# Gathering the edges of three hops in dense tiles, with border tiles visited twice by tables

## The chip, the cores and the metric

The kernel runs on one core of one Trainium2 chip. The metric is the device time of one execution in microseconds. The kernel before took 8714.15 us in the median of three runs (8712.95 to 8715.98).

## The reference

A graph of 6250 nodes with 128 features and 206250 directed edges goes through two layers. Layer 0 adds up weighed neighbour rows and applies a two-layer net and a layer norm. Layer 1 makes three hops, and each needs a softmax over the edges of every head node:

```python
for _ in range(N_HOPS):
    h = agg[head]
    t = agg[tail]
    right = jnp.tanh(rel * t @ k_w)
    att = jnp.sum((h @ q_w) * right, axis=1)
    e = jnp.exp(att - seg_max[head])
    w = e / seg_sum[head]
    summed = jax.ops.segment_sum(w[:, None] * rel * t, head, num_segments=n)
    agg = summed / jnp.maximum(cnt, 1.0)[:, None]
    agg = agg / jnp.maximum(norm, 1e-12)
    out = out + agg + entity_emb
```

`head` is `dst` and `tail` is `src`; `rel` is the row of a table of 64 edge types.

## The kernel before, in words

Edges are sorted by head node. 128 head nodes make a section (49 of them, `z.sections`), 128 edges a tile, four tiles a group. In the hops every section's edges are padded up to whole tiles, so that a tile belongs to one section: 1664 slot tiles (`z.slot_tiles`), 416 groups (`z.slot_groups`). Layer 0 works on 1664 tiles too and sorts beside it; a stage between the layers runs the net, fetches the sorted words by 13 indirect DMAs, and fills the tables of the hops: for each slot tile the 128 tail nodes (`slot_others`), the place of its section in the transposed queries (`at_column`) and in the accumulator (`slot_wide`), and a row that marks a section's first tile (`parted`). Places without an edge get a filler row and a relation out of range.

A hop is one block in which each engine runs its own step function once for each of the 416 groups, in a loop unrolled eight times (`marked_pipeline`, lines 196 to 208); a lag tells how many groups a part stands behind the step's number. Semaphores tie the engines together.

- GpSimd (`pool_rows`, lines 690 to 722, the gather is line 695) gathers the 128 tail rows of a tile by one indirect DMA, four to a group, into a ring of 8 groups (`tails`). The first 8 groups are written out, the rest is a loop. It waits for the product of the group 8 back, for a copy of the indices, and for the transposes of the group 4 back.
- VectorE (`vector_hop`) makes the product of relation and tail rows (`product`, line 1936, one instruction of 128x512 for a group, out of the relations' bank), updates the accumulator tile by tile (`update`, line 1928) at places that it loads into registers for two groups at a time (`load_two_groups`, line 736), keeps the running minimum of the attention (`running`, line 1952; `falling`, lines 1960 to 1963), and makes the masked minimum of each tile (`least`, line 1943). In hop 0 it also writes the one-hot types and masks (`types`, lines 1969 and 1970). The order of a step is written out by hand: in hop 0 product, types, running, falling, update, least; in hops 1 and 2 product, update, falling, least, running.
- TensorE (`tensor_hop`) transposes the products (line 2023), multiplies by k_w (line 2017), forms the attention (line 2002), transposes the weights (line 2011) and sums (line 2032); in hop 0 it also looks up the relations (lines 1993 and 1994).
- ScalarE (`scalar_hop`) copies between banks and SBUF, takes tanh and exponents (line 2081), and copies the indices for GpSimd (`scalar_idx`, line 731).
- SyncE (`sync_hop`) brings each tile's queries (line 1912) and, in hops 1 and 2, the relations kept by hop 0 (line 1906).

A wait of a step on a count is a sequencer's instruction (line 122) or rides on the next instruction; in the loop the count is a register that is raised once a step (line 178).

## Time and profile before

| what | value |
|---|---|
| median of three runs | 8714.15 us (8712.95 to 8715.98) |
| the profiled execution, span from first to last instruction | 8712.3 us |
| mean granted TensorE clock | 0.929 |
| busy: TensorE / VectorE / ScalarE / GpSimd | 82% / 75% / 70% / 73% |
| gathers of the hops, line 695 | 4992, 4715.5 us busy |
| gathers of layer 0, line 695 | 1664, 1597.8 us busy |

The profile lists one execution. Busy time of an engine leaves out what its sequencer does: register sums, register loads, waits and the issue of DMAs. Idle time in front of an instruction is put down to what released it; "issue" means that nothing in the profile was waited for. The hops lie at 2284 to 4420, 4420 to 6552 and 6552 to 8681 us.

### The profile page before, as it was taken

What the parts mean: (1) busy time and instruction counts of PE and PEld (TensorE: products, weight loads), DVE (VectorE), ACT (ScalarE), POOL (GpSimd) and SP (SyncE); (2) the same over time, 40 slices, a digit from 0 to 9 for tenths busy, and PEclk for the clock granted to TensorE, in tenths of its full rate; (3) what the DMA queues carried; (4) which work ended last, traced back from release to release, by engine and by line L of the source; (5) the groups of instructions that cost most, each with busy time, mean ns of one, the idle gap of its engine ahead of it and who ended that gap; (6) DMA issues with size and microseconds to landing.
All of it is one profiled execution on the core that took longest, in us unless ns stands there. A gap on an engine that the chain in (4) does not pass through costs nothing. (4 is left out here: it accounts for less than half of the span.)

```text
span 8712.3 us, 204897 instructions
## 1 busy us (share of the span) xinstructions
PE 7124.9 (82%) x47127; PEld 5387.3 (62%) x47127; DVE 6509.2 (75%) x27899; ACT 6085.7 (70%) x15921; POOL 6383.2 (73%) x6731
## 2 busy tenths in 40 slices
PE   5777777777799999999978888888877888888885
PEld 4555555555577777777756666666655666666664
DVE  7888888887687777777766666666676666666667
ACT  3888888888677666666656666666666666666665
POOL 5777777777677777777757777777766777777774
PEclk7778777777899999999989999999999999999998
DMA  3222222222487777777756666666656666666664
GB/s 87 54 54 54 54 54 54 54 53 53 149 242 239 235 236 237 235 236 235 237 165 183 184 184 184 184 183 185 184 150 187 184 183 184 183 185 184 183 184 126
DMA packets 1179568, 1398.54 MB, mean 161 GB/s; under 512 B 215099, under 2 KB 882524, under 8 KB 1179020
## 3 DMA queue, kind: packets, MB, share of 16 engines
q1 hardware_dynamic: 963382, 949.73, 34.7%
q0 software_dynamic: 215440, 443.43, 20.8%
q10 hardware_dynamic: 480, 2.48, 0.1%
q8 instruction: 88, 1.44, 0.1%
q14 instruction: 178, 1.46, 0.1%
HBM read 884.72 MB, written 182.91 MB: 123 GB/s over the span
## 5 line engine op out<-in xcount | busy, mean ns | idle before, releaser
L695 POOL DMA_INDIRECT tails<-node_rows,idx x4992 | 4715.5, 945 | 1647.4 <-issue 1477.3
L2081 ACT ACTIVATE weight<-att,low 128x128 f32<-128x128 f32 x4992 | 1594.9, 390 | 1344.3 <-DVE low L1952 983.5
L1928 DVE SCALAR_TENSOR_TENSOR acc<-acc,fade,banks 128x129 f32 x4992 | 1738.0, 348 | 748.4 <-issue 236.6
L695 POOL DMA_INDIRECT l_rows<-in_x_dram,l_idx x1664 | 1597.8, 960 | 507.2 <-issue 480.3
L2032 PE MATMUL banks<-rt,weight_t 128*128 128x129 f32 x9984 | 1571.4, 287 | 246.7 <-DVE acc L1928 215.3
L2032 PEld LDWEIGHTS banks<-rt,weight_t 128*128 128x128 f32 x9984 | 1274.4, 191 | 488.5 <-issue 240.2
L1936 DVE TENSOR_TENSOR rt<-banks,tails 128x512 f32<-128x512 f32 x1248 | 861.5, 690 | 768.3 <-DMA tails<-node_rows,idx 746.9
L2002 PE MATMUL banks<-right,window 128*128 128x128 f32 x9984 | 1327.8, 276 | 0.3
L2017 PE MATMUL banks<-rtt,k_sb 128*128 128x512 f32 x2496 | 1282.6, 596 | 10.5 <-ACT right L2059 10.5
L2002 PEld LDWEIGHTS banks<-right,window 128*128 128x128 f32 x9984 | 1215.2, 192 | 7.0 <-issue 2.3
L2023 PE MATMUL banks<-ident,rt 128*128 128x128 f32 x4992 | 781.0, 279 | 525.0 <-ACT rtt L2064 473.7
L1943 DVE CUSTOM_DVE_ANT_0 att<-banks,agg 128x128 f32<-128x128 f32 x4992 | 1150.7, 287 | 32.1 <-PE banks L2002 30.0
L2023 PEld LDWEIGHTS banks<-ident,rt 128*128 128x128 f32 x4992 | 543.4, 142 | 675.7 <-DVE rt L1936 641.2
L2011 PEld LDWEIGHTS banks<-ident,weight 128*128 128x128 f32 x4992 | 590.3, 141 | 468.9 <-issue 436.4
L1516 PE MATMUL banks<-l_weighed,l_hot 128*128 128x128 f32 x3328 | 658.2, 360 | 241.2 <-issue 178.6
L1516 PEld LDWEIGHTS banks<-l_weighed,l_hot 128*128 128x128 f32 x3328 | 569.7, 259 | 360.8 <-issue 306.2
L1504 ACT ACTIVATE l_weighed<-l_rows,l_weights 128x128 f32<-128x128 f32 x1664 | 531.2, 389 | 361.2 <-DMA l_rows<-in_x_dram,l_idx 353.9
L2011 PE MATMUL banks<-ident,weight 128*128 128x128 f32 x4992 | 771.8, 277 | 3.5 <-ACT weight_t L2054 3.3
L1366 PE MATMUL banks<-in_column,paid 128*64 128x256 f16 x3264 | 567.4, 332 | 246.1 <-ACT in_column L1355 197.8
L2059 ACT ACTIVATE right<-banks 128x512 f32<-128x512 f32 x1248 | 723.2, 579 | 21.6 <-PE banks L2017 21.3
L2054 ACT ACTIVATE weight_t<-banks 128x512 f32<-128x512 f32 x1248 | 724.2, 580 | 2.1 <-PE banks L2011 2.1
L2064 ACT ACTIVATE rtt<-banks 128x512 f32<-128x512 f32 x1248 | 720.9, 578 | 1.5 <-PE banks L2023 1.5
(331 smaller groups left out, 9384.3 us busy)
## 6 DMA issues: line engine op xcount, KB each, us to landing
window<-qt SPq DMA_DIRECT2D x4992, 64.0 KB
agg<-pairs_kept SPq DMA_DIRECT2D x832, 384.0 KB
pairs_kept<-agg SPq DMA_DIRECT2D x416, 384.0 KB
rows_in<-tile_rows SPq DMA_DIRECT2D x208, 512.0 KB
tails<-node_rows,idx POOLq DMA_INDIRECT x4992
l_rows<-in_x_dram,l_idx POOLq DMA_INDIRECT x1664
node_rows<-agg SPq DMA_DIRECT2D x4, 1024.0 KB, 6.0
out_dram<-result SPq DMA_DIRECT2D x3, 1024.0 KB
```

The costliest lines, as they stand in the source:

```text
L695: e.indirect_dma_start(out=rows[:, g, t, :], out_offset=None, in_=of, in_offset=bass.IndirectOffsetOnAxis(ap=idx[:, b, first + t:first + t ...
L1516: mm = s.e.matmul(bank[g2][:, t * P:t * P + P], hot[:, g2, t, :], weighed[:, g2, t, :], start=True, stop=True)
L1928: e.scalar_tensor_tensor(to, to, fade[:, g8, t:t + 1], bank[b_acc + t // 2][:, t % 2 * WIDE:t % 2 * WIDE + WIDE], ALU.mult, ALU.add).then_ ...
L1936: s.e.tensor_tensor(rt[:, g8, :, 0:z.D], of, tails[:, g8, :, :], ALU.mult).then_inc(s_made.h, 1)
L1943: last = s.e.tensor_tensor_reduce(att[:, g2, t, :], bank[b_att][:, t * P:t * P + P], mask_in(g8)[:, t, :], 1.0, START, ALU.add, ALU.min, t ...
L2002: mm = s.e.matmul(bank[b_att][:, t * P:t * P + P], window[:, g4, t, :], right[:, g2, t * P:t * P + P], start=True, stop=True)
L2011: mm = s.e.transpose(bank[b_et][:, t * P:t * P + P], weight[:, g2, t, :], ident[:, :])
L2017: s.e.matmul(bank[b_kw][:, :], k_sb[:, :], rtt[:, s.slot(lag, 2), :], start=True, stop=True).then_inc(s_kw.h, 1)
L2023: mm = s.e.transpose(bank[b_rtt][:, t * P:t * P + P], rt[:, s.slot(lag, RING), t, 0:z.D], ident[:, :])
L2032: mm = s.e.matmul(bank[b_acc + t // 2][:, t % 2 * WIDE:t % 2 * WIDE + WIDE], weight_t[:, s.slot(lag, 2), t, :], rt[:, s.slot(lag, RING), t ...
L2054: s.e.activation(weight_t[:, s.slot(lag, 2), :, :].rearrange("p t d -> p (t d)"), bank[b_et][:, :], ACT.Copy).then_inc(s_ets.h, 1)
L2081: last = s.e.activation(weight[:, g2, t, :], att[:, g2, t, :], ACT.Exp, scale=-1.0, bias=low[:, g8, t + 1:t + 2])
```

## The change

The padded tiles stay as the frame of the hops' loops, now called visits: 416 groups of four visits. The gathers follow dense tiles instead, 128 edges each without regard to sections: 403 groups, 1612 tiles. A dense tile with edges of two sections is visited twice. Four tables, filled between the layers, tell for each visit where its dense tile lies in the ring (`pair_row`), how many gathers must have landed (also in `pair_row`), its section's places (`column_row`, `wide_row`) and whether it begins a section (`begun_by`). The masks hide the edges of another section.

GpSimd's gathers are written out, all 403 groups of a hop, into a ring of 16 groups; the indices are read out of the table without a copy by ScalarE. `drift` is 52, the number of visits more than dense tiles. Two semaphores count the landings of even and odd groups.

```diff
+            def pool_tails(e, rows, of, s_free, s_landed):
+                for g in range(z.dense_groups):
+                    if g >= 2:
+                        e.wait_ge(s_landed[g % 2].h, s_landed[g % 2].at(16 * GROUP * (g // 2)))
+                    if g >= TAILS:
+                        last_visit = (GROUP * (g - TAILS) + GROUP - 1 + z.drift) // GROUP
+                        e.wait_ge(s_free.h, s_free.at(min(last_visit + 1, z.slot_groups)))
+                    for t in range(GROUP):
+                        at = GROUP * g + t
+                        e.indirect_dma_start(out=rows[:, g % TAILS, t, :], out_offset=None, in_=of,
+                                             in_offset=bass.IndirectOffsetOnAxis(ap=dense_others[:, at:at + 1], axis=0)).then_inc(s_landed[g % 2].h, 16)
```

VectorE loads twelve words for two groups ahead of the product: eight places in the ring and four counts of landings. The product is one instruction for each tile.

```diff
+            def load_pair_words(s, e_type, lag, held):
+                if s.i % 2 == 0 and s.live(lag):
+                    _, held[:] = nc.values_load_multi_w_load_instructions(
+                        pair_row[:, bass.ds(s.at(lambda i: PAIR // 2 * (i - lag)), PAIR)], engines=[e_type],
...
                 def product(s, lag):
+                    words = load_pair_words(s, mybir.EngineType.DVE, lag, words_held)
                     if s.live(lag):
-                        g8 = s.slot(lag, RING)
+                        e, g8, places, landed = s.e, s.slot(lag, RING), *words
+                        for r, count in zip(until_landed, landed):
+                            e.reg_alu(r, count, 1, ALU.max)
                         of = bank[b_rel + s.slot(lag, 2)][:, :].rearrange("p (t d) -> p t d", d=z.D)
-                        s.wait_ge((s_rel if first else s_copied, done(lag)), (sp_tail[g8], tail_in))
-                        s.e.tensor_tensor(rt[:, g8, :, 0:z.D], of, tails[:, g8, :, :], ALU.mult).then_inc(s_made.h, 1)
+                        s.wait_ge((s_rel if first else s_copied, done(lag)))
+                        for s_in, r in zip(s_landed, until_landed):
+                            e.wait_ge(s_in.h, r)
+                        for t in range(GROUP):
+                            last = e.tensor_tensor(rt[:, g8, t, 0:z.D], of[:, t, :], tails_flat[:, bass.ds(places[t], z.D)], ALU.mult)
+                        last.then_inc(s_made.h, 1)
```

To make room in SBUF, the weights are written over the attention values (`weight = att`), and `rtt` and `hot_type` move into what the tables leave free. The index copies go from ScalarE:

```diff
-                idx = tensor(ctx, f"idx{hop}", [P, RING // BATCH, BATCH * GROUP], I32)
-                tails = tensor(ctx, f"tails{hop}", [P, RING, GROUP, z.D])
+                tails = tensor(ctx, f"tails{hop}", [P, TAILS, GROUP, z.D])
...
-                weight = tensor(ctx, f"weight{hop}", [P, 2, GROUP, P])
+                weight = att
...
                 def scalar_hop(s):
-                    scalar_idx(s, others, idx, s_made, 2)
...
-                        pool_rows(e, f"hop{hop}", tails, idx, node_rows, s_made, s_rtt, 4)
+                        pool_tails(e, tails, node_rows, s_made, s_landed)
...
-                        first_idx(e, others, idx)
```

In the sort's runs and in the stage between the layers the tables are made in another way. On VectorE's network steps, thirteen fillers of 128x128 and a comparison go; a cleared table, two comparisons and their product over 128x1664, one-hot rows of the dense tiles (13 blocks of 180) and a dozen instructions over 13 columns come. Behind the fetch of the sorted words:

```diff
-                    e.tensor_tensor(tail, tail, filler, ALU.add).then_inc(s_cut.h, 1)
...
-                    e.tensor_scalar(at_column[:, :], at_float[:, :], float(P), -float(P), ALU.mult, ALU.add).then_inc(s_emb.h, 1)
-                    e.tensor_scalar(slot_wide[:, :], at_column[:, :], WIDE / P, None, ALU.mult)
+                    for k, a in enumerate(stretches):
...
+                        e.tensor_copy(pairs[:, :, 0:8], bank[k + 4][H // 2:H // 2 + 1, 0:n].rearrange("o (k w) -> o k w", w=8))
+                        for m, at in ((0, H), (1, H + H // 2)):
+                            e.tensor_copy(pairs[:, :, 8:PAIR].rearrange("o k (h m) -> o k h m", m=2)[:, :, :, m],
...
-                    for b in range(z.sblocks):
-                        mm = e.transpose(bank[b // GROUP][:, b % GROUP * P:b % GROUP * P + P], tail[:, b, :], ident[:, :])
+                    for c, n in dense_bank:
+                        to = bank[c // GROUP][:, c % GROUP * P:c % GROUP * P + n]
+                        whole = c + 1 == z.sblocks
+                        mm = e.matmul(to, tail[:, c, :], tile_hot[:, c, z.drift:z.drift + n], start=True, stop=whole)
+                        if not whole:
+                            mm = e.matmul(to[:, P - z.drift:n], tail[:, c + 1, :], tile_hot[:, c + 1, 0:n - P + z.drift], start=False, stop=True)
```

## Rows read from the trace of the kernel before

**Rows 1.** Stretches of layer 0, hop 0 and hop 1: us busy of each engine, clock.

```profile
core 0: us, PE busy (x) PEld busy (x) DVE busy (x) ACT busy (x) POOL busy (x), PEclk, DMA share, GB/s
300.00:2200.00 1900.00, 1378.86 (x9567) 1048.47 (x9567) 1572.05 (x4797) 1564.94 (x3579) 1442.13 (x1502) 0.77 0.21 54
2600.00:3600.00 1000.00, 985.95 (x6811) 739.19 (x6809) 788.45 (x3803) 696.92 (x1905) 756.21 (x800) 1.00 0.78 236
4700.00:6300.00 1600.00, 1314.35 (x8334) 998.55 (x8334) 1107.76 (x5449) 1087.12 (x3043) 1209.24 (x1283) 1.00 0.65 184
```

**Rows 2.** GpSimd's groups, 4700 to 6300 us: busy, mean ns | idle before, releaser.

```profile
L695 POOL DMA_INDIRECT tails<-node_rows,idx x1283 | 1210.7, 944 | 391.1 <-issue 391.1
```

**Rows 3.** Line 695 in hop 1: duration ns min/median/max, first and last start us.

```profile
L695 POOL DMA_INDIRECT tails<-node_rows,idx x1664: 940/944/997, 4420.5 to 6497.1; - x185
```

**Rows 4.** Line 1936, the product, in hops 0, 1 and 2, columns as before.

```profile
L1936 DVE TENSOR_TENSOR rt<-banks,tails x416: 682/686/693, 2309.8 to 4372.5; 128x512 f32<-128x512 f32 x139
...
L1936 DVE TENSOR_TENSOR rt<-banks,tails x416: 676/691/694, 4443.7 to 6499.6; 128x512 f32<-128x512 f32 x139
...
L1936 DVE TENSOR_TENSOR rt<-banks,tails x416: 677/692/693, 6574.4 to 8631.4; 128x512 f32<-128x512 f32 x139
```

**Rows 5.** VectorE's groups, 4700 to 6300 us, columns as in rows 2.

```profile
L1936 DVE TENSOR_TENSOR rt<-banks,tails 128x512 f32<-128x512 f32 x320 | 221.2, 691 | 266.3 <-DMA tails<-node_rows,idx 266.3
```

**Rows 6.** VectorE's groups, 2600 to 3600 us.

```profile
L1928 DVE SCALAR_TENSOR_TENSOR acc<-acc,fade,banks 128x129 f32 x802 | 279.8, 349 | 153.6 <-issue 74.0
...
L1936 DVE TENSOR_TENSOR rt<-banks,tails 128x512 f32<-128x512 f32 x200 | 137.7, 688 | 44.2 <-DMA tails<-node_rows,idx 43.8
```

**Rows 7.** Timeline, hop 1: start us, us, instruction, [idle before <-releaser].

```profile
5503.35 0.94 POOL L695 DMA_INDIRECT tails<-node_rows,idx  x1 [0.30 <-issue]
...
5504.81 0.23 DVE L1952 TENSOR_TENSOR_SCAN low<-tables,low,tile_low 128x4 f32<-128x4 f32 x1
...
5506.03 0.69 DVE L1936 TENSOR_TENSOR rt<-banks,tails 128x512 f32<-128x512 f32 x1 [0.98 <-DMA tails<-node_rows,idx]
...
5506.93 1.80 DVE L1928 SCALAR_TENSOR_TENSOR acc<-acc,fade,banks 128x129 f32 x4 [0.21 <-issue]
```

**Rows 8.** Timeline of VectorE, hop 0.

```profile
3506.45 0.28 DVE L1943 CUSTOM_DVE_ANT_0 att<-banks,agg 128x128 f32<-128x128 f32 x1
...
3506.66 0.29 DVE L1943 CUSTOM_DVE_ANT_0 att<-banks,agg 128x128 f32<-128x128 f32 x1
...
3507.29 0.69 DVE L1936 TENSOR_TENSOR rt<-banks,tails 128x512 f32<-128x512 f32 x1
3507.89 0.53 DVE L1969 TENSOR_SCALAR agg<-rows_in,row 128x512 bf16<-128x512 bf16 x1
...
3509.11 0.16 DVE L1963 TENSOR_TENSOR fall<-fall,tables 128x4 f32<-128x4 f32 x1
3509.97 1.80 DVE L1928 SCALAR_TENSOR_TENSOR acc<-acc,fade,banks 128x129 f32 x4 [0.70 <-issue]
```

**Rows 9.** Line 1481, a sum of two inputs in layer 0.

```profile
L1481 DVE TENSOR_TENSOR acc<-acc,banks x1664: 268/289/293, 103.5 to 2201.6; 128x128 f32 x185
```

**Rows 10.** Line 736, register loads of VectorE's sequencer (DVEq), whole run.

```profile
L736 DVEq TENSOR_LOAD <-tables x627: 344/599/1950, 2327.4 to 8653.0; - x157
...
L736 DVEq TENSOR_LOAD <-l_at_wide x416: 338/344/370, 103.0 to 2197.9; - x139
```

**Rows 11.** Sequencer's instructions, lines 178 (twice: one step, all), 122 and 1928.

```profile
L178 DVEq FUSED_REGOPS  x1: 46/46/46, 3506.8 to 3506.8; - x1
...
L178 DVEq ALU_OP  x969: 40/40/50, 2341.0 to 8630.6; - x194
...
L122 DVEq EVENT_SEMAPHORE  x4512: 21/21/21, 105.8 to 8633.9; - x197
...
L1928 DVEq FUSED_REGOPS  x4992: 46/46/56, 2332.8 to 8655.9; - x200
```

**Rows 12.** Timeline at the end of the stage between the layers.

```profile
2266.94 1.03 DVE L1767 TENSOR_SCALAR l_rows<-l_rows 128x1664 int32<-128x1664 int32 x1 [6.31 <-DMA l_rows<-slots,tile_row]
...
2270.74 1.89 DVE L1773 TENSOR_TENSOR pay<-pay,l_low_of 128x1664 f32<-128x1664 f32 x1
```

More of the change, by code:

```diff
@@ L739, in load_sections @@
             return values
+        def load_pair_words(s, e_type, lag, held):
+            if s.i % 2 == 0 and s.live(lag):
+                _, held[:] = nc.values_load_multi_w_load_instructions(
+                    pair_row[:, bass.ds(s.at(lambda i: PAIR // 2 * (i - lag)), PAIR)], engines=[e_type],
+                    min_val=0, max_val=1 << 15, skip_runtime_bounds_check_because="places in a ring and counts of transfers")
+            if s.live(lag):
+                first, rest = s.i % 2 * GROUP, 8 + s.i % 2 * 2
+                in_ring = [nc.s_assert_within(place, 0, (TAILS * GROUP - 1) * z.D, skip_runtime_bounds_check_because="a tile's place in the ring")
+                           for place in held[first:first + GROUP]]
+                return in_ring, held[rest:rest + 2]
         def load_two_groups(s, e_type, at_section, most, lag, held):
@@ L1408, in vector_runs @@
-                e.wait_ge(s_ranks.h, 2)
-                e.tensor_copy(region[:, 0:1], bank[b_runs][0:H, 2 * K:2 * K + 1]).then_inc(s_table.h, 1)
-                e.tensor_tensor(section_start[:, :], bank[b_runs][0:H, 2 * K:2 * K + 1], past[:, :], ALU.add)
+                ahead_of_section, edges_ahead = bank[b_runs][0:H, 0:2 * K], bank[b_runs][0:H, 2 * K:2 * K + 1]
+                e.tensor_copy(ahead[:, :, :], ahead_of_section.rearrange("s (k w) -> s k w", w=2)).then_inc(s_table.h, 1)
+                e.tensor_tensor(region[:, :], edges_ahead, row_words[0:H, :], ALU.add).then_inc(s_table.h, 1)
@@ L1444, in tensor_runs @@
                 mm.then_inc(s_places.h, 1)
+                e.wait_ge(s_table.h, 25)
+                e.matmul(bank[b_runs][0:H, 96:99], step_to_next[:, :], of_section_now[:, :], start=True, stop=True).then_inc(s_ranks.h, 1)
             def pool_fetch(e, k):
@@ L1716, in fillers @@
-                    def fillers(a, b):
-                        def step():
-                            for n in range(a, b):
-                                e.scalar_tensor_tensor(filler[:, n, :], column[:, :], limits[:, n:n + 1], column[:, :], ALU.is_ge, ALU.mult)\
-                                    .then_inc(s_cut.h, 1)
-                        return step
+                        e.wait_ge(s_starts.h, 3)
+                        per_tile = bank[6][:, 0:4 * z.sblocks].rearrange("t (b w) -> t b w", w=4)
@@ L1825, in gnn_two_layers @@
                 s.base += node_groups
[L1827 to L1828 removed]
+        for s, n in ((s_half, 3), (s_clear, 3), (s_tables, 3), (s_starts, 4), (s_left, 2), (s_across, 1), (s_marks, 1), (s_moves, 1), (s_places, 1)):
             s.base = n
@@ L1853, in gnn_two_layers @@
                 qt = tensor(ctx, f"qt{hop}", [P, z.NP])
-                idx = tensor(ctx, f"idx{hop}", [P, RING // BATCH, BATCH * GROUP], I32)
-                tails = tensor(ctx, f"tails{hop}", [P, RING, GROUP, z.D])
+                tails = tensor(ctx, f"tails{hop}", [P, TAILS, GROUP, z.D])
+                tails_flat = tails[:, :, :, :].rearrange("p u t d -> p (u t d)")
+                s_landed = [sp_tail[2 * hop], sp_tail[2 * hop + 1]]
+                assert all(s.base == tails_base for s in s_landed)
                 first = hop == 0
@@ L1862, in gnn_two_layers @@
                 pair_in = Ring(0, RING, 16, s_pair[0].base)
-                tail_in = Ring(2 if first else 0, RING, 16 * GROUP, sp_tail[0].base)
                 windows_in = Ring(4 if first else 2, UNROLL, 16 * GROUP, s_win[0].base)
@@ L1866, in gnn_two_layers @@
                 window = tensor(ctx, f"window{hop}", [P, UNROLL, GROUP, P])
-                hot_type = tensor(ctx, f"hot_type{hop}", [P, 2, GROUP, P], BF16) if first else None
+                hot_type = tables[:, spare_at + 2 * BANK:spare_at + 2 * BANK + GROUP * P].bitcast(BF16).rearrange("p (u t q) -> p u t q", u=2, t=GROUP)
                 spare = agg[:, :, :].rearrange("p t d -> p (t d)")
@@ L1875, in mask_in @@
                     return spare[:, place * KEEP + BANK:place * KEEP + KEEP].bitcast(BF16).rearrange("p (t q) -> p t q", t=GROUP)
-                rtt = tensor(ctx, f"rtt{hop}", [P, 2, BANK])
+                rtt = tables[:, spare_at:spare_at + 2 * BANK].rearrange("p (u k) -> p u k", u=2)
                 right = tensor(ctx, f"right{hop}", [P, 2, BANK])
@@ L2212, in _ @@
                         vector_q(e)
-                        marked_pipeline(e, f"hd{hop}", vector_hop, z.slot_groups, deep, base, (row_in, kept_out, tail_in) if first else (tail_in,))
+                        until_landed[:] = [e.alloc_register(f"hop{hop}_landed{n}") for n in range(2)]
+                        marked_pipeline(e, f"hd{hop}", vector_hop, z.slot_groups, deep, base, (row_in, kept_out) if first else ())
+                        for r in until_landed:
+                            e.free_register(r)
                         vector_nodes(e)
```

215 lines of the change are left out of this document (139 added, 76 removed).

## The prediction

> **What bounds the kernel now.** I read the table of stretches first, because the diff touches the three hops and little else. In each hop GpSimd is in a gather three quarters of the time, yet VectorE is busy for only 69 to 79% and TensorE for 82% (hops 1 and 2) or 99% (hop 0) [rows 1]. So I read who waits. GpSimd never waits: in hop 1 it spends 1283 gathers on 1210.7 + 391.1 us, 1.2485 us each, and all idle time is the same 0.30 us behind an instruction [rows 2]. Its 1664 gathers run from 4420.5 to 6497.1, 1.2487 us apart [rows 3], and the products that read them, one for each group of four tiles, keep that pace: 4.970 us a group in hop 0, 4.954 and 4.957 in hops 1 and 2 (last start less first start, by 415) [rows 4]. The gathers are the bound, and 52 fewer of them would free 52 x 1.2487 = 65 us a hop.
>
> The second question is how far behind the next engine is. VectorE's product waits for gathered rows 266.3 us in 320 groups of hop 1 and 44.2 us in 200 groups of hop 0 [rows 5, 6]. Without that wait its step would take (1600 - 266.3) / 320 = 4.17 us in hops 1 and 2 and (1000 - 44.2) / 200 = 4.78 us in hop 0. TensorE in hop 0 is as near: 985.95 / 200 = 4.93 us busy a group [rows 1]. The room is 0.8 us a group in two hops and 0.2 us in the first, and the change spends on exactly this engine.
>
> **The change, part by part.** All durations are of the one profiled execution, whose span is 8712.3 us; the median of the three runs, 8714.15, is 1.9 above it, so the sum on the span stands for the median too.
>
> Gathers: 403 groups instead of 416. GpSimd's floor falls to 1612 x 1.2487 = 2013 us a hop, 4.85 us for each of the 416 groups that every other engine still runs. Writing the gathers out saves no time: waits and register sums of the loop already hide in the 0.30 us [rows 2]. The new wait, group g behind the landing of group g - 2, costs nothing: the gather that starts at 5503.35 and the product that waits for it at 5506.03 are 2.7 us apart [rows 7], and a group takes 5. The ring of 16 lets GpSimd run ahead; a group is freed only 13 groups after its place, so the lead in the middle is about three groups, enough against 2.7 us. If VectorE is slower, GpSimd waits behind it at no cost. SyncE's queue keeps its transfers and its loads of places; nothing is moved past it.
>
> Product: one instruction of 128x512 (0.69 us; the next starts 0.60 after it, at 3507.89 behind 3507.29 [rows 8]) becomes four of 128x128 at places read from registers. A 128x128 sum of two inputs, one of them a bank, took 289 ns [rows 9], and 128x128 instructions that don't wait for each other start 0.21 apart [rows 8], so four occupy about 0.86 us: +0.25 a group. Bounds: 0.15 if they overlap better, 0.55 if they don't overlap at all (4 x 0.289 - 0.60).
>
> Pair load: every second group VectorE's sequencer loads 12 words ahead of the product. The trace has loads of 4 words (344 ns) and of 8 (599 ns) [rows 10], so four more words are 255 ns and I take 0.85 us. Bounds: 0.60, as eight, if the last four are free; 1.0, if it is split into 8 and 4. What such a load does is seen in hop 0: the eight-word load of the update stands behind a short instruction that starts at 3509.11, the update starts at 3509.97 and the engine stands idle for 0.70 us [rows 8]. That is 0.86 us of sequencer for 8 words, 1.11 for 12. To it come in every group two register maxima (40 ns), two more semaphore waits (21 ns) and address arithmetic (46 ns) [rows 11]; with as much again between them as an estimate, 0.3 us. So a step with a load holds the sequencer about 1.4 us, one without about 0.45 (the old wait and address included).
>
> What covers that differs. In hops 1 and 2 the product follows the running minimum, which waits for the minima and takes 0.23 us [rows 7]; the sequencer can't pass it earlier. Cover is some 0.2 us, so 1.2 to 1.3 us show in a step with the load and 0.25 in one without: 0.77 a group. In hop 0 the product follows four minima that wait for nothing in between: the sequencer was at the product's register sum at 3506.8, 0.5 us before the product started [rows 8, 11]. So 1.4 - 0.5 = 0.9 shows every second group, 0.45 a group, and nothing in the other. The old eight-word load stays behind the product, now behind a last 0.29 us instruction; it keeps about its 0.21 us of idle in hop 1 [rows 7], +0.03.
>
> VectorE's step is then 4.17 + 0.25 + 0.77 + 0.03 = 5.22 us in hops 1 and 2 and 4.78 + 0.25 + 0.45 = 5.48 in hop 0, above GpSimd's 4.85 in all three. VectorE becomes the bound, and late next are the transposes of the product and the copies behind them, all with lags of whole steps.
>
> Sum: hop 0 (5.48 - 4.970) x 415 = +212 us, hop 1 (5.22 - 4.954) x 415 = +110, hop 2 +109: +431, that is 8712 + 431 = 9143, and 9140 as the forecast.
>
> Costed at nothing: ScalarE's index copies go (its time is not the bound; the first gather of a hop comes up to a microsecond earlier, which a hop bound by VectorE does not feel). The weights now overwrite the attention values; TensorE's order already has the old weights transposed before new values come, so no wait is added. Buffers moved into the tables' space change no instruction. The tables: the new steps on VectorE in the network stage (a second comparison, a product of both, one-hot tiles, a dozen of 13-column ones, against 13 fillers) lie under the fetch of the sorted words, for which VectorE stood 6.31 us idle at 2266.94; behind that a 1.89 us addition goes, 12 more matmuls and 10 short row copies come, some of them ScalarE's [rows 12]. I take 0, with bounds of -3 and +8 us.
>
> **A page against the row.** The rows price a register load at 75 ns a word for eight [rows 10]. The Trainium skill (Runtime: NRT & Kernel Launch, Instruction fetch mechanics) gives about 200 ns a register even in bulk, there for loads from HBM; by it 12 words would be an estimated 2.4 us, and the sum some 965 us more. The trace disagrees: its row, 599 ns for eight, is of this very instruction out of SBUF.
>
> **Rivals.** First, on the other side: the load hides. If the sequencer could run the load during the waits of the step before, VectorE would stay under 4.85 in hops 1 and 2 and GpSimd's saving would come through: -65 us in each, and in hop 0 at best down to TensorE's 4.93, -17: 8565. Against it stands the 0.70 us of idle time behind the old load in every second step of hop 0 [rows 6, 8]; it decides where the whole addition is below 0.68 us a group. Chance 0.09.
>
> Second, half of it: the last four words free, the short sequencer steps hidden, products overlapping well. Hops 1 and 2 reach GpSimd's 4.85 (-43 each), hop 0 pays about 0.15 + 0.28 (5.21, +100): 8726. Chance 0.08, spread over both signs.
>
> Third, loads that take far longer than the median: the slowest in the trace took 1950 ns [rows 10]. If every pair load did, 1.1 us more for two groups, the steps would be 6.03 and 5.77: +1116 us, 9830. (The Trainium skill's figure in Runtime: NRT & Kernel Launch, Instruction fetch mechanics, would give more still, by an estimate.) Median and typical load speak against it: 0.03.
>
> Fourth, the clock: it is granted at 1.00 in the hops and 0.77 in the first stage [rows 1]. Slower hops leave TensorE idle longer. At 0.77 its 1314.35 / 320 = 4.11 us a group would be 5.33, +0.11 in hops 1 and 2: 9235. Chance 0.03, beside the forecast's own side.
>
> That the change doesn't do what it says can be ruled out only in part: gathers do fall to 1612, but the loop of the other engines stays at 416 groups, so nothing but gathers is saved.
>
> **How the numbers follow.** The forecast, VectorE as the bound, has 0.77; its own range is 8820 (loads at 0.60 us and half of the short steps hidden: 5.28 and 4.94 us a group) to 9350 (split loads, +0.08 a group, and products 0.24 apart, +0.09). The whole range of 8770 to 9350 leaves out the hidden load, most of the second rival and the long loads, together 0.2. A measurement of this kernel can tell 0.2%, 17 us, from no change. Faster: 0.09 and a third of the second rival, 0.12. Within 0.2%: 0.03. Slower: 0.85.
>
> **What would show it.** Right: VectorE's product no longer waits for gathered rows but starts after idle time put down to issue; products four to a group, some 0.21 apart; loads of about 850 ns; GpSimd idle for semaphores, released by the product; starts of the groups about 5.5 us apart in hop 0 and 5.2 in the others. Wrong: GpSimd's idle time stays 0.30 and the groups come every 4.85 us; or the products still wait for DMA; or the load is no longer than 600 ns.

## The result, and the profile after

The changed kernel takes 9325.6 us (median, 9320.1 to 9327.4) where the one before takes 8714.0: 1.070 times as long, 95% interval 1.069 to 1.072. Its profiled execution has a span of 9322.9 us, 610.6 more than before.

Where the time went is seen in the starts of the products, line by line the counterpart of [rows 4]. The product is now line 2040, four instructions a group; the last start is that of a group's fourth, 0.6 us behind its first.

```profile
L2040 DVE TENSOR_TENSOR rt<-banks,tails x1664: 278/282/293, 2319.9 to 4689.3; 128x128 f32<-128x128 f32 x185
...
L2040 DVE TENSOR_TENSOR rt<-banks,tails x1664: 280/282/294, 4759.0 to 6962.7; 128x128 f32<-128x128 f32 x185
...
L2040 DVE TENSOR_TENSOR rt<-banks,tails x1664: 280/282/293, 7037.9 to 9242.8; 128x128 f32<-128x128 f32 x185
```

That is 5.71, 5.31 and 5.31 us a group where it was 4.970, 4.954 and 4.957 [rows 4]: 306 us more in hop 0, 147 in each of the others. The first product of hop 0 starts at 2319.9 instead of 2309.8, another 10. These four make the 610.6; the stretches between the hops are as long as before.

Who is the bound? The stretches of hop 0 and hop 1, and GpSimd's gathers (line 749) in that of hop 1, columns as in [rows 1, 2]:

```profile
core 0: us, PE busy (x) PEld busy (x) DVE busy (x) ACT busy (x) POOL busy (x), PEclk, DMA share, GB/s
2600.00:3600.00 1000.00, 914.96 (x5946) 657.36 (x5944) 720.59 (x3844) 597.07 (x1573) 659.36 (x700) 1.00 0.69 206
4800.00:6400.00 1600.00, 1245.55 (x7801) 957.72 (x7800) 1097.96 (x6001) 1019.21 (x2700) 1128.88 (x1198) 0.96 0.61 172
```

```profile
L749 POOL DMA_INDIRECT tails<-node_rows,tables x1198 | 1129.9, 943 | 471.4 <-issue 359.7 <-DVE rt L2040 111.8
```

Before, GpSimd never waited in hop 1 [rows 2]. Now it waits 111.8 us for the product, that is, for places of the ring to come free. So gathers are no longer the bound, and every engine is less busy than before. VectorE is busy for only 69% of hop 1 and yet sets the pace, by what its sequencer does in between. The groups of VectorE in the same stretch, and the timeline of one step with a load and the beginning of the next:

```profile
L2026 DVE SCALAR_TENSOR_TENSOR acc<-acc,fade,banks 128x129 f32 x1200 | 417.7, 348 | 202.5 <-issue 84.4
...
L2040 DVE TENSOR_TENSOR rt<-banks,tails 128x128 f32<-128x128 f32 x1200 | 265.5, 284 | 234.3 <-DMA tails<-node_rows,tables 201.8 <-issue 17.5
```

```profile
5803.49 0.23 DVE L2057 TENSOR_TENSOR_SCAN low<-tables,low,tile_low 128x4 f32<-128x4 f32 x1 [0.15 <-DVE tile_low L2048]
5805.16 0.89 DVE L2040 TENSOR_TENSOR rt<-banks,tails 128x128 f32<-128x128 f32 x4 [1.45 <-DMA tails<-node_rows,tables]
5806.60 1.79 DVE L2026 SCALAR_TENSOR_TENSOR acc<-acc,fade,banks 128x129 f32 x4 [0.55 <-issue]
...
5809.88 0.28 DVE L2057 TENSOR_TENSOR_SCAN low<-tables,low,tile_low 128x4 f32<-128x4 f32 x1 [0.15 <-DVE tile_low L2048]
5810.20 0.89 DVE L2040 TENSOR_TENSOR rt<-banks,tails 128x128 f32<-128x128 f32 x4
```

In the step with the load the product starts 1.67 us behind the running minimum, in the step without it 0.32. The profile puts the idle time down to the gathered rows, yet GpSimd is waiting for the product, so the rows had long landed. The starts of both lines over hop 1 agree: the last gather that a product can need starts at least some 12 us ahead of it (with the border tiles taken as evenly spread), where 2.7 us were enough before [rows 7]. The profile puts a wait down to the semaphore that came last, and a register load is no such event. What the sequencer did is seen in the loads of hop 1: line 772 is the new pair load of twelve words, line 765 the old one of eight (VectorE's and SyncE's). The last row is line 765 at the end of hop 2, when no pair load is made any more:

```profile
L772 DVEq TENSOR_LOAD <-tables x150: 1065/1143/1261, 4800.5 to 6390.3; - x150
...
L765 DVEq TENSOR_LOAD <-tables x150: 814/818/953, 4802.5 to 6392.3; - x150
...
L765 SPq TENSOR_LOAD <-tables x150: 521/527/537, 4807.2 to 6397.0; - x150
...
L765 DVEq TENSOR_LOAD <-tables x4: 343/600/609, 9246.3 to 9264.0; - x4
```

Two things stand out. The pair load takes 1143 ns, not the 850 of the forecast. And the old load, which nobody touched but for the row of the table that it reads, takes 818 instead of 599 [rows 10], though it is back at 600 once it is alone. SyncE's load of eight words is as it was.

### The profile page after: what moved, and what is told of

It reads as the page before. It is cut to its first block and busy times, and to the rows that moved or that the text cites. A ratio compares the mean times of both kernels' runs of the same rounds, so it can differ in the third digit from the quotient of the medians.

```text
span 9322.9 us, 211621 instructions
## 1 busy us (share of the span) xinstructions
PE 7333.7 (79%) x47184; PEld 5505.1 (59%) x47184; DVE 6765.5 (73%) x31661; ACT 6056.4 (65%) x15292; POOL 6233.7 (67%) x6574
## 5 line engine op out<-in xcount | busy, mean ns | idle before, releaser
L749 POOL DMA_INDIRECT tails<-node_rows,tables x4836 | 4562.1, 943 | 2331.1 <-issue 1390.6
L2186 ACT ACTIVATE att<-att,low 128x128 f32<-128x128 f32 x4992 | 1594.7, 390 | 1365.1 <-DVE low L2057 1261.4
L2040 DVE TENSOR_TENSOR rt<-banks,tails 128x128 f32<-128x128 f32 x4992 | 1103.4, 284 | 917.8 <-DMA tails<-node_rows,tables 722.2
L2122 PE MATMUL banks<-tables,k_sb 128*128 128x512 f32 x2496 | 1376.1, 635 | 10.8 <-ACT right L2164 10.1
L2107 PE MATMUL banks<-right,window 128*128 128x128 f32 x9984 | 1356.7, 279 | 26.7
L2107 PEld LDWEIGHTS banks<-right,window 128*128 128x128 f32 x9984 | 1234.4, 194 | 69.5 <-DVE tile_low L2048 65.1
L2116 PEld LDWEIGHTS banks<-ident,att 128*128 128x128 f32 x4992 | 623.3, 147 | 534.1 <-issue 500.8
L2176 ACT ACTIVATE agg<-banks 128x512 f32<-128x512 f32 x416 | 248.9, 598 | 925.8 <-DVE rt L2040 925.8
L2116 PE MATMUL banks<-ident,att 128*128 128x128 f32 x4992 | 803.4, 285 | 4.9 <-ACT weight_t L2159 4.3
```

The source lines that it names most:

```text
L749: e.indirect_dma_start(out=rows[:, g % TAILS, t, :], out_offset=None, in_=of, in_offset=bass.IndirectOffsetOnAxis(ap=dense_others[:, at:at ...
L2040: last = e.tensor_tensor(rt[:, g8, t, 0:z.D], of[:, t, :], tails_flat[:, bass.ds(places[t], z.D)], ALU.mult)
L2107: mm = s.e.matmul(bank[b_att][:, t * P:t * P + P], window[:, g4, t, :], right[:, g2, t * P:t * P + P], start=True, stop=True)
L2116: mm = s.e.transpose(bank[b_et][:, t * P:t * P + P], weight[:, g2, t, :], ident[:, :])
L2122: s.e.matmul(bank[b_kw][:, :], k_sb[:, :], rtt[:, s.slot(lag, 2), :], start=True, stop=True).then_inc(s_kw.h, 1)
L2186: last = s.e.activation(weight[:, g2, t, :], att[:, g2, t, :], ACT.Exp, scale=-1.0, bias=low[:, g8, t + 1:t + 2])
```

## The experiments

The kernel before was measured again beside each group of runs, at 8712 to 8719 us; ratios are to those. Paces are microseconds a group in hops 0, 1 and 2, from the starts of the first product of the first and the last group.

| run | median us | ratio, 95% interval | paces |
|---|---|---|---|
| before | 8714.0 | 1 | 4.97, 4.95, 4.96 |
| the changed kernel | 9325.6 | 1.0702 (1.0689 to 1.0715) | 5.71, 5.31, 5.31 |
| e1_split | 8719.2 | 1.0007 (0.9997 to 1.0016) | 4.98, 4.95, 4.95 |
| e2_load12 | 8712.8 | 1.0001 (0.9991 to 1.0010) | 4.98, 4.96, 4.96 |
| e3_row0 | 9040.9 | 1.0377 (1.0359 to 1.0394) | 5.45, 5.10, 5.10 |
| e4_ahead | 9075.8 | 1.0420 (1.0402 to 1.0437) | 5.24, 4.98, 5.51 |
| e5_words | 9086.9 | 1.0424 (1.0407 to 1.0441) | 5.44, 5.18, 5.17 |
| e6_row96 | 9028.7 | 1.0359 (1.0341 to 1.0376) | 5.41, 5.10, 5.10 |
| e7_each | 9345.5 | 1.0722 (1.0704 to 1.0740) | 5.69, 5.35, 5.32 |
| e8_ahead0 | 8950.2 | 1.0266 (1.0249 to 1.0283) | 5.17, 4.88, 5.36 |
| e9_pair0 | 8760.5 | 1.0045 (1.0028 to 1.0062) | 5.20, 4.89, 4.88 |
| e10_hop0 | 8737.9 | 1.0028 (1.0017 to 1.0040) | 5.12, 4.89, 4.90 |
| e11_types | 9023.4 | 1.0353 (1.0339 to 1.0367) | 5.19, 4.90, 5.51 |
| e12_both | 8743.0 | 1.0032 (1.0021 to 1.0043) | 5.16, 4.89, 4.89 |

**e1_split: is it the four small products?**

```diff
-                        s.e.tensor_tensor(rt[:, g8, :, 0:z.D], of, tails[:, g8, :, :], ALU.mult).then_inc(s_made.h, 1)
+                        for t in range(GROUP):
+                            last = s.e.tensor_tensor(rt[:, g8, t, 0:z.D], of[:, t, :], tails[:, g8, t, :], ALU.mult)
+                        last.then_inc(s_made.h, 1)
```

> The kernel before with nothing changed but the product, written as four instructions of 128x128 at fixed places. Theory (register loads on VectorE's sequencer cost the time, the split only 0.25 us a group): hop 0 goes from 4.970 to about 5.03 us a group, hops 1 and 2 stay at the gathers' pace of 4.955; 8740 us, between 8715 and 8800. Rival (the many small products are the price): groups of 5.3 us and more in all hops, 9200 us or more.

8719.2 us, no change that can be told: VectorE had the room, in hop 0 too. Alone, the split costs nothing; what it costs where VectorE is the bound, this run does not tell.

**e2_load12: the load alone, a miss.** Twelve words were loaded ahead of the product of the kernel before, and not used.

```diff
+                    if s.i % 2 == 0 and s.live(lag):
+                        nc.values_load_multi_w_load_instructions(
+                            at_column[0:1, bass.ds(s.at(lambda i: 2 * (i - lag)), 12)], engines=[mybir.EngineType.DVE],
...
```

> The kernel before with one load of twelve words ahead of the product in every second step, its words not used, from a table on partition 0. Theory, load of 1.15 us as in the changed kernel: hops 1 and 2 have room (4.17 + 0.55 is below 4.955) and keep their time, hop 0 goes to about 5.15 us a group, 8790 us. If the load out of partition 0 takes 0.85 us, as predicted: 8730 us. Rival (loads cost nothing, the product's register addresses and the gathers do): 8714.

8712.8 us, but the trace has no load on that line: it had been dropped, probably because nothing read its words (e5_words, whose words are read, has it). The run says nothing about loads; e5_words asks again.

**e3_row0 and e6_row96: does it matter which rows of the table the loads read?** In the changed kernel VectorE's two loads read partitions 32 and 64. In e3_row0 they read 32 and 0 (SyncE takes 64 for its own), in e6_row96 they read 96 and 64.

```diff
-column_row, wide_row, pair_row = visit_rows[0:1, ...], visit_rows[32:33, ...], visit_rows[64:65, :]
+pair_row, wide_row, column_row = visit_rows[0:1, :], visit_rows[32:33, ...], visit_rows[64:65, ...]
```

```diff
-... visit_rows[32:33, 0:z.slot_tiles], visit_rows[64:65, :]
+... visit_rows[96:97, 0:z.slot_tiles], visit_rows[64:65, :]
```

> The changed kernel with two table rows swapped: the pair words on partition 0, SyncE's places on partition 64. Theory A (a load is slower out of a row of a higher partition): the pair load falls from 1.15 to about 0.85 us, SyncE's rises from 0.53 to about 0.75, the step gets 0.15 us shorter, 9325 - 3 x 62 = 9140 us. Theory B (the partition does not matter, twelve words simply cost more than three halves of eight): loads and time stay, 9325 us.

> The changed kernel with the accumulator places on partition 96 instead of 32; the pair words stay on 64. Theory C (a load takes about 0.22 us more when VectorE's previous load was from the other half of the partitions, below or from 64 on): loads of 0.60 and 0.85 to 0.95 us, as with rows 0 and 32, about 9040 us. Theory D (only partition 0 is quick beside another row): loads of 0.82 and 1.15 us, 9325 us.

9040.9 and 9028.7 us: a change of one line gives back 285 and 297 us, nearly half of the loss. The loads in hop 1, first of e3_row0:

```profile
L772 DVEq TENSOR_LOAD <-tables x156: 846/950/1207, 4808.3 to 6395.0; - x156
...
L765 DVEq TENSOR_LOAD <-tables x157: 592/597/648, 4799.5 to 6396.8; - x157
L765 SPq TENSOR_LOAD <-tables x156: 521/525/537, 4804.0 to 6391.2; - x156
```

and of e6_row96:

```profile
L772 DVEq TENSOR_LOAD <-tables x157: 846/939/1079, 4802.2 to 6399.6; - x157
...
L765 DVEq TENSOR_LOAD <-tables x156: 592/597/729, 4803.9 to 6391.2; - x156
```

Theory A, that a higher partition is slower, falls: in e3_row0 SyncE's load out of partition 64 takes 525 ns as out of 0, and the load out of 32, whose place had not changed, fell from 818 to 597. Theory C (in the second expectation) stands. 0 with 32 and 64 with 96 are quick together, 32 with 64 are not: a load takes some 0.2 us more when VectorE's load before it came from the other side of partition 64. No run tried 0 with 64 or 32 with 96, so a peculiarity of 32 and 64 alone is not ruled out, and what the chip does in that time no run shows.

**e5_words: VectorE's part of the change without the rest.** The kernel before, with padded tiles and its old gathers; twelve words are loaded from partition 0 and enter the addresses of four products as zeros.

```diff
+                        _, words_held[:] = nc.values_load_multi_w_load_instructions(
+                            at_column[0:1, bass.ds(s.at(lambda i: 2 * (i - lag)), 12)], engines=[mybir.EngineType.DVE],
...
+                        for t in range(GROUP):
+                            nothing = (words_held[s.i % 2 * GROUP + t] + words_held[8 + s.i % 2 * 2 + t % 2]) >> 15
...
+                            last = s.e.tensor_tensor(rt[:, g8, t, 0:z.D], of[:, t, :], tails_flat[:, bass.ds(place, z.D)], ALU.mult)
```

> The kernel before (padded tiles, 1664 gathers a hop, ring of 8) with VectorE's part of the change alone: twelve words loaded ahead of the product in every second step, out of the places' table on partition 0, and four 128x128 products whose addresses use those words (shifted away to zero, so the places stay the fixed ones). No landing counts, no dense gathers. The load of the run before it had been dropped as its words were unused; here they are used. Theory (VectorE's sequencer is the price): about the pace of the run with the row on partition 0, less the landing counts: 5.35 us a group in hop 0, 5.05 in hops 1 and 2, 8950 us, 8850 to 9050. Rival (dense gathers, the written-out GpSimd code or the landing waits are the price): 8720 to 8750.

9086.9 us, paces 5.44, 5.18 and 5.17: the whole loss that is left with the rows on one side, and somewhat more than the 9050 expected at most (its address sums are longer, which may be why), without a dense gather in it. Its product stands idle for 203.1 us in 308 groups of hop 1, and here the profile calls it by its name:

```profile
L1945 DVE TENSOR_TENSOR rt<-banks,tails 128x128 f32<-128x128 f32 x1231 | 274.4, 284 | 203.1 <-issue 188.0
```

So it is VectorE's part, the four products with their loads and address sums, and not the gathers, the landing counts or GpSimd's written-out code. Loads and address sums were not taken apart here; the next runs move the loads alone.

**e4_ahead, e8_ahead0 and e9_pair0: loads where other work covers them.** In hops 1 and 2 of e4_ahead the pair load goes between the issue of the minima and the running minimum, in hop 0 behind the types; the accumulator's places are loaded there in the other steps. Each unrolled loop of eight steps must load single groups at its seam, so the table keeps six words for a group (four places, two counts) in a row.

```diff
+                        types(s, 0)
+                        load_ahead(s, wide_row, GROUP, (z.sections - 1) * WIDE, 7, False, wides_held)
+                        load_ahead(s, pair_row, WORDS, 1 << 15, 1, True, words_held)
                         running(s, 5)
...
+                        least(s, 4)
+                        load_ahead(s, pair_row, WORDS, 1 << 15, 0, False, words_held)
+                        if s.i % TURN:
+                            load_ahead(s, wide_row, GROUP, (z.sections - 1) * WIDE, 7, True, wides_held)
+                        running(s, 4)
```

> The changed kernel with both register loads moved to where VectorE still has queued work: in hops 1 and 2 between the issue of the minima and the running minimum, in hop 0 behind the types; pair words and accumulator places are loaded in alternate steps, so that one load at most stands in most steps. Computation and instructions are otherwise the same. Theory (loads with nothing queued in front of them are the price): hops 1 and 2 fall to GpSimd's 4.85 us, hop 0 to 4.95; about 8590 us, 8560 to 8680. Rival 1 (the split product is the price): above 9100. Rival 2 (a load costs its whole duration wherever it stands): 9325, no change.

> The run with both loads moved ahead (e4_ahead) and, besides, the pair words on partition 0 and SyncE's places on 64, so that VectorE's two loads come from one half of the partitions. Theory (what is left of a load behind the work queued in front of it is the price, and changing the half costs 0.22 us a load): loads of twelve words fall from 1.08 to 0.85 us, of eight from 0.82 to 0.60, of four from 0.57 to 0.35; VectorE's step falls below GpSimd's 4.85 us in hops 1 and 2 and to 5.0 to 5.05 in hop 0. 8660 us if the stalls of 3.9 us at the end of the loop in hop 2 do not come back, 8860 if they do. Rival (the moved loads lose nothing by the half): 9075.

> As e8_ahead0, but in hops 1 and 2 the accumulator places are loaded where the changed kernel loads them, eight at a time behind the product; only the pair load stands ahead, behind the issue of the minima. Hop 0 as in e8_ahead0. Theory: hops 1 and 2 take 5.10 less half of the 0.55 us that the minima cover, 4.83 to 4.9 us a group, hop 0 5.0 to 5.05; 8690 us, 8650 to 8760. Rival (cover at the minima is smaller than read, as the running minimum waits for them anyway): 5.0 us a group and more, 8780 and above.

e8_ahead0 is e4_ahead with the rows of e3_row0; e9_pair0 is e8_ahead0 with the accumulator's places loaded behind the product again in hops 1 and 2. e4_ahead came out 490 us above its expectation. Three things are seen. Its rows are still on 32 and 64 (e8_ahead0 gives back 126). Its loads behind the minima have less cover than a load takes: the running minimum, in front of which 0.15 us of idle time is usual in a step without a load there (5809.88 above), has 0.58 in this one, behind an eight-word load of 818 ns (and 0.97 in the next, at 5506.55, behind a pair load of 1203 ns):

```profile
5501.38 0.23 DVE L2072 TENSOR_TENSOR_SCAN low<-tables,low,tile_low 128x4 f32<-128x4 f32 x1 [0.58 <-DVE tile_low L2063]
```

And hop 2 has a stall that nobody had asked for, at the end of each turn of the loop. The timeline of VectorE in hop 2:

```profile
8017.34 0.16 DVE L2083 TENSOR_TENSOR fall<-fall,tables 128x4 f32<-128x4 f32 x1
8021.63 0.29 DVE L2063 CUSTOM_DVE_ANT_0 att<-banks,agg 128x128 f32<-128x128 f32 x1 [4.13 <-issue]
```

Some 4 us for eight steps are 0.5 a group, about the difference between 4.98 in hop 1 and 5.51 in hop 2, which have the same instructions. The DMA table of the page tells what came in that time:

```profile
q14 instruction: 477, 3.91, 0.1%
```

The changed kernel has 226 packets there, and so has e3_row0: 250 more are fetched, five in each of 50 turns, all of them in hop 2 (271 packets between its first and last product, 21 in hop 1). e8_ahead0 and e11_types have the stall in hop 2 as well (both 477 packets), the other runs not. The Trainium skill (Runtime: NRT & Kernel Launch, Instruction fetch mechanics) says that a taken branch to a target outside the current window of two pages of code has to wait until that page is fetched. The packets agree. By it, such a stall would depend on where the loop comes to lie and not on what it does; hops 1 and 2, of the same instructions, fit that, but no run moved a loop and changed nothing else.

e8_ahead0, with it, is still 90 us above what was expected for that case, 60 of them in hop 0 (5.17). e9_pair0, without it, takes 8760.5: 4.89 and 4.88 us a group in hops 1 and 2, below the 4.95 of the kernel before. Hop 0 stays at 5.20 instead of 5.0 to 5.05.

**e7_each: six and four words in every step, a miss that taught most.** Rows as in e3_row0, each step loads the words of its own group.

```diff
+                        words = load_one(s, pair_row, WORDS, 1 << 15, 0)
                         running(s, 4)
                         product(s, 0, words)
                         update(s, 7, load_one(s, wide_row, GROUP, (z.sections - 1) * WIDE, 7))
```

> The changed kernel with the pair words on partition 0, and each step loading its own words, six for the product and four for the accumulator: in hops 1 and 2 the six behind the issue of the minima and the four behind the product, in hop 0 both behind the types. Computation is the same. Theory (a load costs what is not covered by work queued in front of it, about 0.55 us at the minima and 0.9 at the types): VectorE's step falls to 4.7 to 4.9 us in hops 1 and 2, GpSimd's 4.85 decides; hop 0 about 5.0; 8650 us, 8590 to 8800. Rival (loads cost their whole duration wherever they stand, and two a step cost more than one and a half every second): 9000 or more.

9345.5 us. Its loads of six words, four steps of hop 1 in a row:

```profile
L784 DVEq TENSOR_LOAD <-tables x1: 1542/1542/1542, 5500.4 to 5500.4; - x1
...
L784 DVEq TENSOR_LOAD <-tables x1: 818/818/818, 5506.2 to 5506.2; - x1
...
L784 DVEq TENSOR_LOAD <-tables x1: 1450/1450/1450, 5511.2 to 5511.2; - x1
...
L784 DVEq TENSOR_LOAD <-tables x1: 823/823/823, 5517.2 to 5517.2; - x1
```

Six words cost more than eight, and every second time more than twelve. A group's words begin 24 bytes behind those of the last, so every second group begins off a 16-byte boundary. VectorE's loads, where nothing else holds them up, come near one count: a fixed 0.1 us, and some 0.25 us for each read, where a read brings four words from a 16-byte boundary, or else one word. Four words are one read (344 ns), eight are two (599) [rows 10], twelve three (846 at the least), six in line are one and two singles (818), six out of line are six (1450, where the count gives 1600). The count is worked out from these rows; that reads are what is counted is an inference, and SyncE's eight words at 525 ns do not fit it.

**e10_hop0, e11_types and e12_both: hop 0.** In e10_hop0 the pair load of hop 0 goes back ahead of the product, always twelve words. e11_types also puts the types ahead of the product. e12_both takes e10_hop0 and drops the counts from hop 0. The first edit, against e9_pair0:

```diff
-                        types(s, 0)
-                        load_ahead(s, wide_row, GROUP, (z.sections - 1) * WIDE, 7, False, wides_held)
-                        load_ahead(s, pair_row, WORDS, 1 << 15, 1, True, words_held)
+                        load_ahead(s, pair_row, WORDS, 1 << 15, 2, False, words_held)
+                        product(s, 2)
+                        types(s, 0)
+                        load_ahead(s, wide_row, GROUP, (z.sections - 1) * WIDE, 7, False, wides_held)
...
-                        product(s, 1)
```

> As e9_pair0 in hops 1 and 2. In hop 0 the pair load goes back ahead of the product in every second step (no more single-group loads whose six words start off a 16-byte boundary), the accumulator places stay behind the types. Theory (per second step the pair load shows 0.95 + 0.3 less 0.6 of cover, the other load nothing): hop 0 falls from 5.20 to 5.05 us a group, 8700 us, 8660 to 8740. Rival (the single loads were no matter, the cover was): hop 0 stays at 5.2 or rises to 5.3, 8760 to 8800.

> As e10_hop0, and in hop 0 the types stand ahead of the product, with the pair load between them (it then has a minimum and both types queued in front of it, 0.85 us) and the other load behind the product (0.6 us). Theory: 0.25 us shows in every second step for the one and 0.15 for the other, VectorE's step is 4.95 to 5.0, at TensorE's 4.93; 8670 us, 8640 to 8720. Rival (types ahead of the product make the product late for TensorE's transposes): hop 0 above 5.2, 8760 or more.

> Hops 1 and 2 as in e10_hop0 (dense gathers, pair load behind the minima, pair words on partition 0). In hop 0 the landing counts are not loaded: a visit waits for the gathers of the group of its own number, which is always enough, since a visit's dense tile has no higher number than the visit; 52 gathers are repeated at the end, so that hop 0 makes 1664 again. Its load ahead of the product shrinks from twelve words to eight (0.60 us for 0.85 to 0.95), one wait and two register sums go. Theory: 0.38 us less shows in every second step, 0.19 a group; VectorE then takes 4.93 in hop 0 and the gathers' 4.99 decides; 8738 - 0.13 x 415 = 8685 us, 8670 to 8705, faster than both kernels. Rival (the waits on rows, not the load, set hop 0's 5.12): 8730 to 8760.

e10_hop0 takes 8737.9, hop 0 at 5.12, not 5.05. It is the best version with dense tiles and still 0.28% behind the kernel before. In hop 1 GpSimd hardly waits for the product any more (13.1 us in 4800 to 6400, where the changed kernel has 111.8):

```profile
L750 POOL DMA_INDIRECT tails<-node_rows,tables x1260 | 1189.1, 944 | 410.7 <-issue 397.5 <-DVE rt L2055 13.1
```

The gathers are nearly the bound again there, at 4.89 and 4.90 us a group in hops 1 and 2: 1260 of them at the 1.2487 us of [rows 3] would fill 1573 of the 1600 us. And the dense tiles pay: 27 and 24 us in the two hops, of the 65 that 52 gathers are worth. Hop 0 costs 61 (2123.9 us from the first product to the last, for 2062.7).

e11_types lost some 250 us to the stall in hop 2 (5.51 for 4.90) and gained nothing in hop 0 (5.19). e12_both shortened hop 0's pair load to eight words (the median of all its loads in 2600 to 3600 falls from 877 to 676 ns), and hop 0 did not follow: 5.16. Its product is idle for 82.0 us in 193 groups, in e10_hop0 for 93.4 in 195.

```profile
L2062 DVE TENSOR_TENSOR rt<-banks,tails 128x128 f32<-128x128 f32 x772 | 170.0, 282 | 82.0 <-issue 51.7 <-DMA tails<-node_rows,tables 30.2
```

The time is that of the rival of its expectation, but the rival's reason, waits on rows, does not hold for the 5.12 of e10_hop0: there the last gather that a product can need starts 11 us or more ahead of it, counted as above. In e12_both itself, which waits for later groups than it needs, that lead is 5.9 us in the median and 2.7 at the least, so waits on rows may have taken back what the shorter load gave. The run does not show that the load no longer matters. TensorE has little room by then. In e10_hop0 it is busy for 969.89 of these 1000 us, 4.97 a group, and of the other 30 us its transposes (line 2146) wait 23.8 for the product, 49 times. What makes the product late in those steps of e10_hop0, its load or something else, stays open.

## Why the forecast came out as it did, step by step

**The bound before, and who takes its place: held in hops 1 and 2, in part in hop 0.** GpSimd waits for the product, VectorE sets the pace in all three hops. That the gathers were the bound before does not hold for hop 0: there GpSimd waited for others 20.7 us in 1000, while TensorE was busy for 985.95 [rows 1], so there was hardly anything to win:

```profile
L695 POOL DMA_INDIRECT tails<-node_rows,idx x800 | 757.0, 946 | 243.8 <-issue 223.1 <-DVE rt L1936 14.3 <-PE banks L2023 6.4
```

The floor of 4.85 us was set against paces that are counted in another way. Four gathers take 4 x 1.2487 = 4.995 us, yet the products showed 4.954, because the first gather of hop 1 starts 23 us ahead of the first product (4420.5 and 4443.7) [rows 3, 4]. So 52 gathers are worth 65 us in one rival and 43 in the other; counted as the paces are, the floor is 4.954 - 65 / 415 = 4.80, and the 4.88 to 4.90 of e9_pair0 and e10_hop0 stay 0.1 above it. The sum for the lower end of the range comes to 8828, not 8820. Neither changes the forecast.

**The split product: held.** Four instructions of 0.282 us, some 0.20 apart, 0.89 us for 0.69, starting one after another; e1_split shows that it fits into the room that was there. Where VectorE is the bound it counts, as 0.20 us a group for the 0.25 of the forecast.

**The pair load: its duration failed in size.** The text took 0.85 us, from 344 ns for four words and 599 for eight [rows 10], with 1.0 as the upper bound. Measured are 1.14 in hop 1. The steps of 255 ns were right, and 846 ns is the least in e3_row0 and e6_row96; what was missing is that the rows lie on both sides of partition 64, and that a load out there is not always the shortest (950 in the median).

**"The old eight-word load keeps about its 0.21 us of idle, +0.03": failed.** It read the same number of words, so it was costed as unchanged; its row was moved from partition 0 to 32, and the pair load came in between. 818 ns for 599: in hop 1 the update now stands idle for 202.5 us in 300 groups, 0.68 each; before it was 161.1 in 320 groups, 0.50. That is +0.17, not +0.03. The row of before:

```profile
L1928 DVE SCALAR_TENSOR_TENSOR acc<-acc,fade,banks 128x129 f32 x1280 | 445.1, 348 | 161.1 <-issue 30.0 <-DVE acc L1928 9.0
```

**The short sequencer steps: over-sized.** A step without a load was to show 0.25 us in hops 1 and 2. Over the stretch of hop 1 the product in such a step starts 0.33 us behind the running minimum (median), of which 0.23 is the running minimum: 0.1 shows.

**How these add up.** In hop 1 the idle time before the product is 234.3 / 300 = 0.78 us a group, where the forecast put 0.77. That term came out by luck: the load was 0.3 us too short in the text and the short steps too long, and the two cancel. The step is then 4.17 + 0.20 + 0.78 + 0.17 = 5.32 us (5.31 measured), and the miss of 0.09 in hops 1 and 2 is the old load's 0.14 less the product's 0.05. In hop 0 the pair load does miss. VectorE's groups there:

```profile
L2026 DVE SCALAR_TENSOR_TENSOR acc<-acc,fade,banks 128x129 f32 x696 | 243.0, 349 | 155.6 <-issue 84.0 <-DVE acc L2026 5.2
...
L2040 DVE TENSOR_TENSOR rt<-banks,tails 128x128 f32<-128x128 f32 x700 | 154.4, 284 | 110.9 <-DMA tails<-node_rows,tables 75.9 <-issue 34.9
```

The idle time before the product is 110.9 / 175 = 0.63 us for 0.45, and that before the update 155.6 / 174 = 0.89 for the 0.77 of before [rows 6]: 4.78 + 0.20 + 0.63 + 0.12 = 5.73 (5.71 measured, 5.48 forecast). In all, hop 0 took 306 us more for the 212 of the forecast, each other hop 147 for 110.

With VectorE's rows on one side the kernel takes 9029 to 9041 us, paces of 5.41 to 5.45 and 5.10, and the forecast of 9140 (5.48 and 5.22) would have been about 105 too high instead of 185 too low. So the forecast lies near the result partly because a cost that it did not have, the rows on two sides, is set against short steps that it had too long.

**The tables at no cost: a small miss.** The first product comes 10.1 us later, outside the bounds of -3 and +8. The first instruction behind the fetch of the sorted words, in VectorE's timeline:

```profile
2271.03 1.03 DVE L1856 TENSOR_SCALAR l_rows<-l_rows 128x1664 int32<-128x1664 int32 x1 [8.22 <-DMA l_rows<-slots,tile_row]
```

It starts 4.1 us later than in [rows 12] (2266.94), so the fetch itself, the cover that was named, comes later; the other 6 lie behind it. VectorE waits longer there than before (8.22 for 6.31), so its new steps are not what is late. GpSimd's thirteen fetches begin 3.0 us later (2248.32 for 2245.32), behind the sort's last writes into the table that they read; what delays those was not tried.

**The rivals.** A load that hides: e4_ahead and e9_pair0 show that the place decides. In the place that it has in the changed kernel nearly all of it shows: a step with a load has 1.45 us of idle time (5805.16 above). Long loads, as if the slowest were the rule: no, but the price did move in that direction. The clock: it did fall a little, to a mean of 0.96 in hop 1, where TensorE is busy for 1245.55 / 300 = 4.15 us of a step of 5.31; TensorE isn't the bound.

**The page.** The text held a figure of the Trainium skill (Runtime: NRT & Kernel Launch, Instruction fetch mechanics), about 200 ns a register, against the row. For words in line the row decides: 71 to 95 ns a word for twelve. For six words out of line it is 242 to 257 a word, somewhat above the page's figure. If a word out of line is one read, as counted above, the page's figure is near the price of a read (0.25 us here), and the rows of before show only loads of four and eight words in line.

## What to carry to other kernels

Work that an engine's sequencer does by itself is not in the busy time: before adding a register load, find what is queued in front of it, and put it behind the issue of several long instructions rather than behind a short one that waits. An operation that is not edited can still change its price when its data moves; what a change lays out anew (row, alignment, distance) belongs in the list of its parts. Where a bound is removed from one engine, the gain is at most the room on the next: here the gathers gave back 65 us a hop, TensorE left at most 17 of them in hop 0 by the forecast, and the best arrangement kept 27 and 24 us in two hops and lost 61 in the first. None that was tried came out ahead of the kernel before.

## What the runs showed of the hardware that I had not expected

The price of VectorE's register loads out of SBUF did not follow the number of words: 344, 599 and 846 ns for four, eight and twelve words in line, but 1450 to 1542 ns for six words that begin off a 16-byte boundary. Two loads of one engine that alternate between partitions 32 and 64 cost 0.2 us more each (818 for 597, 1143 for 939 to 950), between 0 and 32 or 64 and 96 nothing. And a loop of the same instructions ran in one hop without a stall and in the next with some 4 us at each turn, with 250 more packets of instructions.
